# ScalarE's column sums of the transposed media moved from the full-array phases into the column phases that follow them

**Trace summary.** How to read it: one execution, slowest core, us unless ns; L and a number is a source line. 1 busy time by engine, 2 the same in 40 slices (tenths; PEclk the granted TensorE clock), 3 DMA queues, 4 the chain that set the end, 5 groups by cost and what they waited for, 6 DMA issues and landing times.

```text
span 870.5 us, 18230 instructions
## 1 busy us (share of the span) xinstructions
PE 833.8 (96%) x7777; PEld 699.4 (80%) x7777; DVE 587.1 (67%) x968; ACT 464.3 (53%) x727; POOL 401.1 (46%) x189
## 2 busy tenths in 40 slices
PE   4999999999999999999999999999999999998986
PEld 3788878888888788888888888888888778887775
DVE  6856788867567888675677886756788622126375
ACT  4755655657356566573566665735555441126352
POOL 2445565655625656556256565562566650000002
PEclk9999999999999999999999999999999999999999
DMA  9000001000000010000000000000000700000201
GB/s 285 23 1 2 2 2 39 2 2 2 2 1 2 4 37 1 2 2 2 2 1 2 2 1 2 2 2 2 1 2 4 214 1 1 1 1 1 76 1 48
DMA packets 20559, 16.80 MB, mean 19 GB/s; under 512 B 1008, under 2 KB 19456, under 8 KB 20480
## 3 DMA queue, kind: packets, MB, share of 16 engines
q1 hardware_dynamic: 20192, 15.38, 6.0%
q10 hardware_dynamic: 288, 0.27, 0.1%
HBM read 14.59 MB, written 1.05 MB: 18 GB/s over the span
## 4 chain that ended last, share of the span: by engine, by line
PE 78%; DVE 12%; ACT 5%; POOL 2%; issue 1%; DMA 1%; ACTq 0%; POOLq 0%; DVEq 0%
PE psum L1284 21%; PE psum L1298 17%; PE psum L345 13%; PE psum L1253 6%; PE psum L1209 4%; PE psum L1313 3%; PE psum L1060 3%; PE psum L1074 3%; PE psum L1148 2%; DVE mx L901 2%; DVE k_lo L890 2%; DVE ot L931 1%; PE psum L1304 1%; ACT k_hi L608 1%; POOL acc L450 1%
## 5 line engine op out<-in xcount | busy, mean ns | idle before, releaser
L450 POOL TENSOR_TENSOR acc<-acc,ring 128x1024 f32<-128x1024 f32 x128 | 306.7, 2396 | 18.7 <-POOL acc L445 0.5
L901 DVE TENSOR_REDUCE mx<-psum 128x2 f32<-128x800 f32 (+2 forms) x256 | 245.4, 989 | 86.6 <-PE psum L1253 74.7
L631 ACT ACTIVATE ring<-psum 128x1024 f32<-128x1024 f32 x192 | 197.0, 1027 | 64.5 <-PE psum L1284 58.0
L445 POOL TENSOR_TENSOR acc<-ring 128x1024 f32<-128x1024 f32 x32 | 76.9, 2404 | 274.4 <-ACT ring L631 274.4
L1298 PE MATMUL psum<-ring,v 128*64 128x256 f32 (+1 forms) x1664 | 186.7, 381 | 1.7
L1298 PEld LDWEIGHTS psum<-ring,v 128*64 128x64 f32 (+1 forms) x1664 | 116.6, 137 | 61.1 <-DVE k_lo L890 3.9
L1284 PE MATMUL psum<-nm,maskrow 64*128 64x256 f32 (+1 forms) x832 | 123.9, 294 | 0.6 <-ACT ring L631 0.6
L1284 PE MATMUL psum<-q_lo,k_hi 64*128 64x256 f32 (+1 forms) x832 | 116.9, 278 | 0.0
L1284 PE MATMUL psum<-q_hi,k_hi 64*128 64x256 f32 (+1 forms) x832 | 116.8, 277 | 0.0
L1284 PE MATMUL psum<-q_hi,k_lo 64*128 64x256 f32 (+1 forms) x832 | 116.5, 277 | 0.0
L623 ACT COPY od<-psum 128x512 f32<-128x512 f32 x32 | 18.8, 588 | 167.8 <-PE psum L1304 167.8
(11 more groups left out here) (150 smaller groups left out, 1351.4 us busy)
## 6 DMA issues: line engine op xcount, KB each, us to landing
nat<-in_ctx_dram SPq DMA_DIRECT2D x7, 768.0 KB
w<-in_L_xattn_W_dram SPq DMA_DIRECT2D x2, 1024.0 KB, 8.7
wo<-in_L_xattn_Wo_dram SPq DMA_DIRECT2D x1, 1024.0 KB, 9.7
out_dram<-t_res SPq DMA_DIRECT2D x8, 128.0 KB, 1.7
mask<-in_mask_BxS_bk_dram SPq DMA_DIRECT2D x4, 200.1 KB, 7.1
nat<-in_ctx_dram SPq DMA_DIRECT2D x2, 384.0 KB, 7.3
ring<-in_L_xattn_Wkv_dram SPq DMA_DIRECT2D x2, 384.0 KB, 6.2
wq<-in_L_xattn_Wq_dram SPq DMA_DIRECT2D x1, 768.0 KB, 6.7
```

The lines of the kernel that those rows point to most:

```text
L445: nc.gpsimd.tensor_tensor(acc[:, :, :, :], ring[:, 0, :, :, :], ring[:, 1, :, :, :], ALU.add)\
L450: nc.gpsimd.tensor_tensor(acc[:, :, :, :], acc[:, :, :, :], ring[:, g, :, :, :], ALU.add)\
L631: nc.scalar.activation(ring[:, g, :, :, :], score_set[m % 2].rearrange("p (h i q) -> p h i q", h=2, i=2), ACT.Exp).then_inc(S["p_ready"], 1)
L901: nc.vector.tensor_reduce(mx[:, t, :, c], pair[:, :, 0:min(c1, KEYS) - c0], axis=AX.X, op=ALU.max).then_inc(S["m_max"], 1)
```

**Starting point.**

| what | value |
|---|---|
| median of 3 runs | 872.42 us |
| the profiled execution's span | 870.5 us |
| TensorE matmul busy | 833.8 us (96%) |
| TensorE weight load busy | 699.4 us (80%) |
| VectorE busy | 587.1 us (67%) |
| ScalarE busy | 464.3 us (53%) |
| GpSimd busy | 401.1 us (46%) |
| ScalarE column sums (`unread<-mt`) | 20 of 243 to 528 ns, each with a read of the accumulator of 185 to 189 ns |
| chain that ended last | TensorE 78%, VectorE 12%, ScalarE 5%, GpSimd 2% |

**Reference program.**

```python
# B = 4, x: (4, 256, 256), media: (4, 1601, 128), media_mask: (4, 1601)
qn = layernorm(x, ln_q_g, ln_q_b)
q = qn @ Wq * scale
kv = media @ Wkv
k, v = jnp.split(kv, 2, axis=-1)
q, k, v = (split_heads(q), split_heads(k), split_heads(v))
sim = jnp.einsum('bhid,bhjd->bhij', q, k)
sim = jnp.where(media_mask[:, None, None, :], sim, neg_inf)
attn = jax.nn.softmax(sim, axis=-1)
out = jnp.einsum('bhij,bhjd->bhid', attn, v)
...
x = x + jnp.tanh(attn_gate) * (out @ Wo)
h = layernorm(x, ln_ff_g, ln_ff_b)
x = x + jnp.tanh(ff_gate) * (gelu(h @ W1) @ W2)
# second layer: softmax(x @ (media @ W_mem.T).T / 16) @ memory_proj, a sigmoid gate, an rms norm
```

**Patch.** ScalarE's part of item "T" becomes an item of its own, "c", which only ScalarE carries out. In the list of the batches the three sums of full-array phase 3 move to the head of column phase 3, and the two of full-array phase 4 to the head of column phase 4, both ahead of ScalarE's copy of the "D" bank. The transposes and VectorE's writes of `mt` stay. In the opening, before the first batch, each sum comes right behind its own "T" as before. `turned` gives the columns of one unit.

```diff
 AHEAD = {"S": PAIRS, "M": PAIRS, "N": PAIRS, "R": PAIRS, "K": PAIRS, "L": PAIRS, "U": PAIRS, "A": PAIRS, "D": PAIRS, "E": PAIRS,
-         "F": PAIRS, "V": PAIRS // 2, "G": PAIRS // 2, "O": 1, "H": 1, "T": 1, "B": 1, "C": 1, "Y": 1, "P": 1, "X": 1, "Z": 1,
+         "F": PAIRS, "V": PAIRS // 2, "G": PAIRS // 2, "O": 1, "H": 1, "T": 1, "c": 1, "B": 1, "C": 1, "Y": 1, "P": 1, "X": 1, "Z": 1,
          "W": 1, "I": 1, "J": 1, "Q": PAIRS // 2}
 FULL_EXTRAS = {2: "G.3 Q.3", 3: "T.1.0 T.1.1 T.1.2", 4: "T.1.3 T.1.4", 5: "W.1", 6: "G.4 Q.4", 7: "G.5 Q.5", 9: "O.0 H.0 G.6 Q.6"}
-COLUMN_EXTRAS = {2: "B.1 J.1", 3: "X.1", 4: "Z.1 C.1 Y.1.0 Y.1.1 Y.1.2 Y.1.3", 5: "P.1.0 P.1.1 P.1.2 P.1.3", 7: "I.1.0 I.1.1"}
+COLUMN_EXTRAS = {2: "B.1 J.1", 3: "c.1.0 c.1.1 c.1.2 X.1", 4: "c.1.3 c.1.4 Z.1 C.1 Y.1.0 Y.1.1 Y.1.2 Y.1.3", 5: "P.1.0 P.1.1 P.1.2 P.1.3", 7: "I.1.0 I.1.1"}
...
 def first_order(body):
 
     ahead = [i for i in body if i[1] >= AHEAD[i[0]]]
-    early = items("""X.1 B.1 T.1.0 T.1.1 T.1.2 T.1.3 Z.1 T.1.4 W.1 J.1 C.1 Y.1.0 Y.1.1 P.1.0 Y.1.2 P.1.1 Y.1.3 P.1.2 P.1.3 G.4
+    early = items("""X.1 B.1 T.1.0 c.1.0 T.1.1 c.1.1 T.1.2 c.1.2 T.1.3 c.1.3 Z.1 T.1.4 c.1.4 W.1 J.1 C.1 Y.1.0 Y.1.1 P.1.0 Y.1.2 P.1.1 Y.1.3 P.1.2 P.1.3 G.4
...
-                    elif kind == "T":
+                    elif kind == "c":
                         c0, c1 = turned(item[2])
                         upto(act, "mt_in", b, n * TUNITS + item[2] + 1)
                         nc.scalar.activation(unread[:, c0:c1], mt[:, c0:c1], ACT.Copy,
```

**Outcome.** About level: a run takes 0.25% less time than it did.

The changed kernel took 870.50 us (median of 9 runs, 869.45 to 871.36); the kernel before, run beside it, 872.51 us. The ratio is 0.9975, with a 95% interval of 0.9966 to 0.9984: 2.0 us less, small but clear of the noise. One of the nine runs of the kernel before took 2096 us, far off every other; it is left out of the ratio, and the median moves by only 0.01 us with it.

A forecast was written before the change was run, and what follows sets the result against it. TensorE was taken to bound the kernel, its matmuls busy for 96% of the span. Closing gaps of 0.47 + 0.18 = 0.65 us in three batches, 1.95 us in all, gave 872.42 - 1.95 = 870.5 us, between 869.2 and 872.0 us.

The forecast's parts named there:

- 0.47 us in phase 3: Full-array phase 3, third key bank: TensorE's idle time behind ScalarE's sums would close, 0.47 us for each of three batches.
- 0.18 us in phase 4: Full-array phase 4, key bank: TensorE's idle time behind ScalarE's sums would close, 0.18 us for each of three batches.
- nothing is given back: After both full-array phases: the 0.65 us gained per batch would be kept, 1.95 us in all.
- The sums fit where ScalarE is idle: Column phases: 1.67 us of sums fit ScalarE's 5.79 us idle; phase 4's end about 137.5 us, needed at 140.26 us.
- the way to a slower time: Column phase 4: two late sums delay VectorE's reduction by 0.86 us, three times, only phase 3's gaps closed: 873.6 us.

**Why the prediction was right in its sum, and where two of its terms were wrong.**

**The main cause of the measured outcome.** In full-array phase 3 three sums of 0.53 us each stood in ScalarE's queue ahead of the copy that empties the first key bank. TensorE came back to that bank, for the third part of the keys, before it was free: it waited for ScalarE's copy and for VectorE's low part of the keys behind it. With the sums moved into the column phase TensorE fills the bank without a wait, and each of the three batches that prepare a next one is 0.73 us shorter there. With the three sums of phase 3 alone moved the kernel took 870.54 us, against 870.50 us with all five moved and 872.51 us before. With one of the three moved a batch gained 0.53 us, so the delay follows the sum's time on ScalarE one for one, until TensorE has no delay left.

**The forecast of 870.5 us.** It said 1.95 us less; 2.0 us were measured. The mechanism of the gain held: a chain from the sums over the key bank's copy and the low part of the keys to TensorE. But two terms missed in opposite ways. Phase 3 brought 2.2 us where 1.41 us were forecast, and phase 4 kept nothing where 0.54 us were forecast. That the total came out so close was luck.

**"0.47 us in phase 3": mis-sized, it is 0.73 us.** The prediction took TensorE's loss from the idle time that the profile prints in front of a matmul. That is counted from the modelled end of the one before, and matmuls overlap. The starts tell the cost. The matmul ahead of the wait and the second one behind it, in the kernel before:

```profile
112.06 0.28 PE L345 MATMUL psum<-wv_hi,mt_lo 128*128 128x256 f32 x1
...
113.09 0.35 PE L345 MATMUL psum<-mt_lo,wk_hi 128*128 128x400 f32 x1
```

They lie 1.03 us apart, and 0.30 us in the kernel after (111.56 and 111.86 us), which makes the 0.73 us. In parts: the key matmul at 112.80 us came 0.74 us behind the one ahead of it and not 0.11 us, 0.63 us late; the next came another 0.29 us later and not 0.19 us, 0.10 us more. TensorE's weight load showed 0.67 us of idle time at that place and was nearer.

**"0.18 us in phase 4": mis-sized, and "nothing is given back": wrong.** At the place itself 0.36 to 0.45 us were won. The printed 0.18 us stands in the first batch alone; in the other two no idle time is printed there, though by the starts TensorE was about 0.35 us late. And one phase later the gain was lost: with the two sums of phase 4 alone moved the kernel took 872.43 us, no different from before. The prediction followed the chain to the key bank and not on to TensorE's next wait, which is for VectorE's maxima of scores. Ahead of these maxima VectorE multiplies two SBUF tiles and then folds the sums of probabilities that GpSimd makes. GpSimd's work starts with the row phase ahead of phase 4, so it does not come earlier by what phase 4 gains. In the first batch VectorE's product stretched from 1.62 to 2.11 us and ended 0.28 us behind GpSimd's last sum in both kernels; TensorE's wait for the maxima grew from 0.30 to 0.80 us. With GpSimd's last sum halved the gain stayed: the kernel took 871.89 us without and 868.50 us with the change, 3.4 us apart, 1.1 us for each batch.

The Trainium skill, page "SBUF — State Buffer", section "Who interferes with whom", says that a VectorE instruction with two SBUF inputs contends with a GpSimd instruction that reads SBUF, and that one waits until the other is done. The trace agrees: the product of two SBUF tiles took 2.11 us beside GpSimd's sums and 0.92 us where the last of them was short, and with the whole sum it ended 0.27 to 0.29 us behind that sum in all three batches of five kernels, though it reads nothing that GpSimd writes. The fold needs GpSimd's sum and would hold VectorE too, at most some 0.2 us less (an estimate: it started 0.20 us behind that sum). No run took the two apart.

**"The sums fit where ScalarE is idle": right.** Three sums end 4.3 us before the copy of the denominators' bank; the two late ones end at 135.7 us and are read at 139.07 us. So the way to a slower time that the prediction named, late sums holding back VectorE's reduction, did not come about: 3.3 us were to spare.

**What to carry to other kernels.**

Side work of an engine that is idle half of the time still costs where it stands ahead of the copy that frees a PSUM bank for the bounding engine; put it into the stretch in which that engine waits anyway, and first follow the chain behind to see which engine ends it. A gain made behind the start of another engine's long work is kept only if that work is not what the chain waits for next. Take the cost of a TensorE wait from the spacing of the starts, with the slower restart, and not from the printed idle time, and look at every batch.

**What the runs showed of the hardware that was not expected.**

The opening, which has the same order of instructions in all of these kernels, varied from one profiled run to the next by up to 1.7 us, nearly as much as the effect: the first copy of the denominators' bank started at 56.15 us (half sum and change), 56.29 (after), 56.78 (before) and up to 57.89 us (phase 3 alone). So spans of single profiles can't be compared to 0.2% (869.3 us with phase 3 alone and 867.9 us with both moves, at medians of 870.54 and 870.50 us), while steps between the same two points of two traces repeated within 0.03 us for phase 3 (0.71 to 0.74 us in nine steps, of three pairs of kernels).

After these waits TensorE's second matmul of 400 columns started 0.28 or 0.29 us behind the first instead of 0.19 us, some 0.10 us on top of the wait, however short: it was there after 0.22 us between starts as after 0.74 us. Behind a wait the weights' load starts together with its matmul (both at 112.80 us), where the next load starts 0.18 us ahead of its own (112.91 and 113.09 us).

VectorE's product of two SBUF tiles of 128x256 took 0.42 us where it ran almost free of GpSimd's sums, and up to 2.11 us in the same place beside them.
